# Expert weights in smaller loads, and more filler matmuls in the front of a vision-transformer block on eight cores

## The chip, the cores and the metric

The kernel runs on the 8 NeuronCores of one Trainium2 chip, two dies of four cores. Each core has a matmul engine (TensorE, "PE"), a vector engine (VectorE, "DVE"), a scalar engine (ScalarE, "ACT"), a general engine (GpSimd, "POOL"), a queue for transfers (SyncE, "SP") and 16 DMA engines. Every core runs the same program on two of the sixteen images; nothing is exchanged between cores. The metric is the device time in microseconds of the slowest core.

## What is computed

Patches are embedded, passed through a retention-like attention and then through a mixture of experts, all in float32. Cut to what matters:

```python
# x: 16 images of 3x112x112 -> 49 patches of 768 values each, D = 128
x = patches @ W_patch + b_patch + pos_embed
K0 = sum((x @ W_spinor + b_spinor) ** 2)
x_enh = ((x @ W_coord + b_coord) @ W_embed + b_embed) * K0 + x
h = (layernorm(x_enh) * ln_gamma + ln_beta) @ W_out + b_out
h = h + attn(layernorm(h))      # 8 heads, decay gamma**(i-j), group norm per head
x2 = layernorm(h)
probs = softmax(x2 @ Wr)        # 64 experts, the best 6 of each token, renormalised
out = x2 + sum(swiglu(x2, sWg[e], sWu[e], sWd[e]) for e in range(2))              # shared
out = out + sum(swiglu(x2, Wg[e], Wu[e], Wd[e]) * gate[:, e] for e in range(64))  # all 64
h = h + out
# swiglu(x, wg, wu, wd) = silu(x @ wg) * (x @ wu) @ wd, every matrix 128x128
```

## The kernel before

Each core holds 98 tokens (2 images of 49) as the columns of 128x98 tiles. It computes all 66 experts (2 shared, 64 routed) densely for its tokens and multiplies the result of each by its gate, so it reads all 66 x 3 weight matrices, 13 MB, into the tile raw_w, which has room for all of them.

The order of every engine's work is written out by hand, one block an engine, with semaphores between them.

SP (L251 to L264) loads embed_in (the patches and W_patch) in two parts, then the second part of mats, and waits for the second part of embed_in. Then it issues the expert loads, one `dma_start` for each entry of LOADS (L47): sixteen of four experts and one of two. Each has its own semaphore in_experts. A load of four experts has a row of 4 x 384 x 4 = 6,144 bytes for each of the 128 partitions.

PE (L575 to L767) has two stages. The *front* (L593 to L705) runs from the embedding products (L589, six chunks of 128) through the attention (L670 to L686), its group norm (L693) and the second layer norm (L705). It is a chain: nearly every product waits for VectorE or ScalarE, which wait for the product before. In the gaps `keep_clock(name)` (L581) issues FILL[name] products of a constant 128x128 bf16 tile with itself into a corner of PSUM that nobody reads; L584 is the line of all of these *fillers*. They compute nothing. FILL (L60) has their numbers: 40 ahead of the first embedding product ("start"), which waits for the first part of embed_in at L594, and 66 in eleven gaps behind it.

The *experts* (L707 to L767) follow: for each unit of five or so experts the gate and up products (gate_up, L712), and four units later the down products (down, L726). Both issue through `product` (L707), which splits each into two halves of 64 columns, L709 and L710. Ahead of the first expert of a load the engine waits for that load's semaphore (L715). The first four experts are multiplied ahead of the router product (L747); the gates are spread over the partitions at L759. ScalarE does silu (L399), VectorE the product with the up result (L549), GpSimd the product with the gate (L321).

The weights of the last load are needed by the units at the end. The output goes out with one transfer at L263.

Of the kernel before, what the change touches and what calls it, by code (L numbers as in the profile page):

```python
# [43 lines left out]
SIZES = [SHARED + FIRST_ROUTED] + [UNIT] * 11 + [3, 2, 2]  # L44
UNITS = [list(range(sum(SIZES[:n]), sum(SIZES[:n + 1]))) for n in range(len(SIZES))]
assert sum(SIZES) == ALL_EXPERTS
LOADS = [4] * 16 + [2]  # L47
LOAD_START = [sum(LOADS[:i]) for i in range(len(LOADS) + 1)]
assert LOAD_START[-1] == ALL_EXPERTS
RING = 3  # L50
# [6 lines left out]
BY_TOKEN = 2  # L57
TOKEN_BANK = GATE_BANKS[len(UNITS) % RING]

FILL = dict(start=40, half=8, spin=1, k0=7, t=2, v0=12, sd1=2, keys=4, stats=5, groups=20, att=4, norm=1)  # L60


def columns(*widths):
# [18 lines left out]
def build(nc, embed_d, mats_d, gn_d, coord_d, spare_d, experts_d, out):  # L82
    with ExitStack() as ctx:
        def sb(name, shape, dt=F32):
            return ctx.enter_context(nc.sbuf_tensor(name, shape, dt))

        def sem(name):
            return ctx.enter_context(nc.semaphore(name))
# [47 lines left out]
        sd1 = sb("sd1", [DIM, IMAGES, PAD])  # L136
# [48 lines left out]
        in_coord, in_first, in_second, in_gn = (sem(f"in_{n}") for n in ("coord", "first", "second", "gn"))  # L185
        in_experts = [sem(f"in_experts{i}") for i in range(len(LOADS))]
        out_stored = sem("out_stored")
# [32 lines left out]
        def real(padded):  # L220
            return padded[:, :, 0:SEQ]
# [30 lines left out]
        def _(sp):  # L252
# [5 lines left out]
            sp.wait_ge(in_embed[-1], 16)  # L258
            for i in range(len(LOADS)):
                es = slice(LOAD_START[i], LOAD_START[i + 1])  # L260
# [315 lines left out]
        def _(pe):  # L576
# [4 lines left out]
            def keep_clock(name, bank=7):  # L581

                for _ in range(FILL[name]):
                    mm(ps[:, bank, 384:512], filler, filler, start=True, stop=True)  # L584
# [35 lines left out]
            mm(ps[0:SPINOR, 1, 0:TOK], embed_in[:, E_SPIN], xT[:], start=False, stop=True).then_inc(p_spin, 1)  # L620
            mm(ps[:, 7, 0:TOK], w_man[:, 0:DIM], xT[:], start=True, stop=True).then_inc(p_man, 1)  # L621
            mm(ps[:, 3, 0:TOK], center[:], xT[:], start=True, stop=False)
            pe.wait_ge(a_spin, 1)
            mm(ps[:, 5, 0:TOK], ones[0:SPINOR, :].broadcast_to([SPINOR, DIM]), spin_sq[:], start=True,  # L624
               stop=True).then_inc(p_k0, 1)
# [21 lines left out]
            pe.wait_ge(v_h, 1)  # L647
            pe.wait_ge(g_wq, 2)
            mm(ps[:, 1, 0:TOK], wq_one[:, 0, :], real(hid_h), start=True, stop=True).then_inc(p_q, 1)  # L649
            pe.wait_ge(a_hsq, 1)  # L650
            mm(ps[:, 6, 0:TOK], mean_all, real(h_sq), start=False, stop=True).then_inc(p_var1, 1)
            mm(ps[:, 2, 0:TOK], wq_one[:, 1, :], real(hid_h), start=True, stop=True).then_inc(p_q, 1)
# [20 lines left out]
            pe.wait_ge(v_hscaled, 1)  # L673
            pe.wait_ge(g_hgn, 1)
            mm(ps[:, 7, 0:TOK], center[:], h_gn[:], start=True, stop=False)
            pe.wait_ge(a_own, IMAGES)
            pe.wait_ge(a_v, 1)
            for t in range(TILES):
# [21 lines left out]
            norm = att_norm[:].rearrange("p i s -> p (i s)")  # L700
# [115 lines left out]
```

## Time and profile before

| | us |
|---|---|
| median of 3 runs | 74.18 (73.5 to 74.85) |
| the profiled execution, its own time | 74.74 |
| span of its slowest core (core 5) | 72.7 |
| span of its fastest core (core 2) | 64.6 |
| PE busy on core 5 | 64.8 |
| DVE, ACT, POOL busy on core 5 | 30.7, 18.0, 20.5 |
| bytes moved by core 5 | 14.22 MB in 3166 packets |

The profile shows one execution. A span is the time from a core's first to its last instruction, and times in it count from that core's own start. The page is that of the slowest core; the other views can be asked of each. PE's busy time says little here, because fillers are counted and because the ends of matmuls are modelled. A float32 product appears as two matmuls (x2), each with a weight load (PEld). The granted clock is a share of 2.4 GHz.

### The profile page before, as it was taken

How to read it: one execution, taken by the hardware profiler on the slowest of the kernel's cores; microseconds unless marked ns; L12 is line 12 of the kernel's file. 1: busy time of each engine (PE TensorE's matmuls, PEld its weight loads, DVE VectorE, ACT ScalarE, POOL GpSimd, SP SyncE). 2: the span in 40 equal slices, each digit the busy share in tenths (PEclk: the TensorE clock that was granted, in tenths of full speed). 3: DMA queues.
4: the chain of work that ended last, by engine and by line, in shares of the span. 5: the costliest groups of instructions: out<-in, count | busy, mean ns of one | idle time of the engine just before them, and what ended most of it. 6: DMA issues, size and time to landing. Idle time of an engine off the chain costs nothing.

```text
span 72.7 us, 2384 instructions; the slowest of 8 cores (64.6 to 72.7 us)
## 1 busy us (share of the span) xinstructions
PE 64.8 (89%) x1042; PEld 60.3 (83%) x1042; DVE 30.7 (42%) x91; ACT 18.0 (25%) x43; POOL 20.5 (28%) x34
## 2 busy tenths in 40 slices
PE   5980999999999999899989993997999999999970
PEld 5970999768999967798969983996999999999940
DVE  4400400110207552525659975076173376384130
ACT  0700001031102566542913330303113303322100
POOL 5800230000000300002055976052432652476300
DMA  0794129999999999999999999999200000000001
GB/s 0 161 219 151 41 54 331 220 223 294 311 294 352 320 308 304 328 342 346 337 298 359 318 320 348 321 378 392 94 0 9 0 0 14 0 0 9 0 0 28
DMA packets 3166, 14.22 MB, mean 196 GB/s; under 512 B 360, under 2 KB 843, under 8 KB 3156
## 3 DMA queue, kind: packets, MB, share of 16 engines
q1 hardware_dynamic: 2992, 13.98, 61.2%
q10 hardware_dynamic: 164, 0.09, 0.8%
q8 instruction: 8, 0.13, 0.7%
q14 instruction: 2, 0.02, 0.1%
HBM read 14.02 MB, written 0.05 MB: 194 GB/s over the span
## 4 chain that ended last, share of the span: by engine, by line
PE 82%; DMA 9%; issue 4%; DVE 2%; ACT 0%; DVEq 0%
PE ps L709 35%; PE ps L710 13%; DMA embed_in<-in_embed 9%; PE ps L584 6%; PE ps L589 4%; PE ps L759 1%; PE ps L617 1%; PE ps L682 1%; PE ps L621 1%; PE ps L627 1%; PE ps L624 1%; PE ps L601 1%; PE ps L605 1%; PE ps L649 1%; PE ps L642 1%
## 5 line engine op out<-in xcount | busy, mean ns | idle before, releaser
L710 PE MATMUL ps<-x2T,raw_w 128*64 128x98 f32 x248 | 28.8, 248 | 1.2 <-issue 1.2
L709 PE MATMUL ps<-x2T,raw_w 128*64 128x98 f32 x248 | 28.9, 248 | 0.3 <-issue 0.3
L709 PEld LDWEIGHTS ps<-x2T,raw_w 128*64 128x64 f32 x248 | 23.2, 136 | 2.7 <-issue 2.7
L710 PEld LDWEIGHTS ps<-x2T,raw_w 128*64 128x64 f32 x248 | 23.3, 136 | 0.0
L321 POOL TENSOR_TENSOR gated<-hid,spread 128x490 f32<-128x490 f32 (+2 forms) x14 | 14.4, 1032 | 15.2 <-DVE hid L549 15.1
L710 PE MATMUL ps<-gated,raw_w 128*64 128x98 f32 x124 | 18.1, 247 | 0.6 <-issue 0.6
L709 PE MATMUL ps<-gated,raw_w 128*64 128x98 f32 x124 | 18.0, 247 | 0.0
L549 DVE TENSOR_TENSOR hid<-silu,ps 128x490 f32<-128x490 f32 (+3 forms) x15 | 8.9, 597 | 12.5 <-ACT silu L399 12.5
L399 ACT ACTIVATE silu<-ps 128x490 f32<-128x490 f32 (+2 forms) x14 | 7.5, 532 | 23.9 <-PE ps L710 23.9
L710 PEld LDWEIGHTS ps<-gated,raw_w 128*64 128x64 f32 x124 | 12.9, 137 | 0.0
L709 PEld LDWEIGHTS ps<-gated,raw_w 128*64 128x64 f32 x124 | 12.9, 137 | 0.0
L584 PE MATMUL ps<-const-bfloat16-1.0 128*128 128x128 bf16 x106 | 11.7, 281 | 0.8 <-PEq L809 0.8
L560 DVE STREAM_TRANSPOSE spread<-ps 128x640 f32<-128x640 f32 (+2 forms) x15 | 11.0, 741 | 0.9 <-PE ps L759 0.9
L584 PEld LDWEIGHTS ps<-const-bfloat16-1.0 128*128 128x128 bf16 x106 | 10.2, 133 | 1.1 <-issue 0.8
L589 PE MATMUL ps<-embed_in 128*128 128x98 f32 x12 | 3.1, 435 | 2.1 <-DMA embed_in<-in_embed 2.1
L589 PEld LDWEIGHTS ps<-embed_in 128*128 128x128 f32 x12 | 2.8, 330 | 2.4 <-DMA embed_in<-in_embed 2.4
L301 POOL TENSOR_SCALAR h_gn<-h_scaled,vectors 128x98 f32<-128x98 f32 x1 | 0.6, 581 | 13.9 <-DVE h_scaled L465 13.9
L305 POOL TENSOR_TENSOR residual<-h2T,x2T 128x98 f32<-128x98 f32 x1 | 0.4, 393 | 8.8 <-DVE x2T L523 8.8
L331 ACT ACTIVATE w_man<-ps 128x129 f32<-128x129 f32 x1 | 0.3, 281 | 8.6 <-PE ps L606 8.6
L428 DVE TENSOR_REDUCE w_sum<-mats 128x1 f32<-128x128 f32 x1 | 0.3, 286 | 4.7 <-DMA mats<-in_mats 4.7
L316 POOL TENSOR_TENSOR gated<-hid,rstd 128x392 f32<-128x392 f32 x1 | 0.9, 947 | 3.4 <-DVE hid L549 3.4
L295 POOL COPY wq_one<-mats 128x64 f32<-128x64 f32 x2 | 0.4, 236 | 5.3 <-DMA mats<-in_mats 5.3
(186 smaller groups left out, 78.5 us busy)
## 6 DMA issues: line engine op xcount, KB each, us to landing
raw_w<-in_experts SPq DMA_DIRECT2D x16, 768.0 KB, 20.1
embed_in<-in_embed SPq DMA_DIRECT2D x1, 452.0 KB, 6.5
raw_w<-in_experts SPq DMA_DIRECT2D x1, 384.0 KB, 24.4
embed_in<-in_embed SPq DMA_DIRECT2D x1, 253.5 KB, 6.8
mats<-in_mats SPq DMA_DIRECT2D x1, 226.0 KB, 6.9
mats<-in_mats ACTq DMA_DIRECT2D x1, 65.0 KB, 6.7
out_t<-out_sb SPq DMA_DIRECT2D x1, 49.0 KB
coord<-in_coord ACTq DMA_DIRECT2D x1, 18.2 KB
```

What stands on the lines that cost most here:

```text
L316: link(nc.gpsimd.tensor_tensor(target, source, rstd2[:].unsqueeze(1).broadcast_to([128, size, TOK]), ALU.mult))
L321: nc.gpsimd.tensor_tensor(target, source, gates, ALU.mult).then_inc(g_gated, 1)
L399: nc.scalar.activation(silu[:, n % RING, unit_cols(n)], source, ACT.Silu).then_inc(a_silu, 1)
L549: nc.vector.tensor_tensor(hid[:, n % HID_RING, unit_cols(n)], silu[:, n % RING, unit_cols(n)], ps[:, UP_BANKS[n % RING], unit_cols(n)], AL ...
L560: nc.vector.transpose(spread[:, n % SPREAD_RING, 0:size * DIM], by_token.rearrange("p b e -> p e b").unsqueeze(3) .broadcast_to([128, size ...
L584: mm(ps[:, bank, 384:512], filler, filler, start=True, stop=True)
L589: ins = mm(ps[:, 0, 0:TOK], chunk[:, TOK:], chunk[:, 0:TOK], start=(k == 0), stop=(k == KCHUNKS - 1))
L601: mm(ps[:, 6, 0:96], coord[0:1, W_BOUT], one_row.broadcast_to([1, 96]), start=False, stop=False)
L605: mm(ps[:, 1, 0:DIM], coord[0:COORD, W_CT], coord[0:COORD, W_MAN], start=True, stop=True)
L617: mm(ps[:, 2, 0:DIM + 1], center[:], w_og[:], start=True, stop=True).then_inc(p_cog, 1)
L709: mm(out_ap[0:COLS], weights[:, 0:COLS], moving, start=start, stop=stop)
L710: return mm(out_ap[COLS:], weights[:, COLS:], moving, start=start, stop=stop)
```

## The change

It does three things. The expert loads have two experts each instead of four, except for the first, which keeps four. The fillers ahead of the first embedding product become 56 instead of 40. The fillers in the gaps of the front get new numbers, and three new places: "sq", "hsq" and "scores".

```diff
-LOADS = [4] * 16 + [2]
+LOADS = [4] + [2] * 31
@@
-FILL = dict(start=40, half=8, spin=1, k0=7, t=2, v0=12, sd1=2, keys=4, stats=5, groups=20, att=4, norm=1)
+FILL = dict(start=56, half=6, spin=5, sq=4, k0=6, t=3, v0=15, hsq=3, sd1=4, keys=5, scores=3, stats=8, groups=28, att=6,
+            norm=1)
@@
             mm(ps[:, 3, 0:TOK], center[:], xT[:], start=True, stop=False)
+            keep_clock("sq", 4)
             pe.wait_ge(a_spin, 1)
@@
             mm(ps[:, 1, 0:TOK], wq_one[:, 0, :], real(hid_h), start=True, stop=True).then_inc(p_q, 1)
+            keep_clock("hsq", 3)
             pe.wait_ge(a_hsq, 1)
@@
             mm(ps[:, 7, 0:TOK], center[:], h_gn[:], start=True, stop=False)
+            keep_clock("scores", 6)
             pe.wait_ge(a_own, IMAGES)
```

On TensorE, at the start of the front (const-bfloat16-1.0 is the fillers' tile), before:

```order
L584 MATMUL ps<-const-bfloat16-1.0 128x128 x40
L589 MATMUL ps<-embed_in 128x98 x4
L600 MATMUL ps<-mats 128x96
L601 MATMUL ps<-coord 128x96
L603 MATMUL ps<-coord,gn 128x48
L604 MATMUL ps<-coord,gn 128x48
L605 MATMUL ps<-coord 128x128
L606 MATMUL ps<-coord 128x1
L584 MATMUL ps<-const-bfloat16-1.0 128x128 x8
L589 MATMUL ps<-embed_in 128x98 x2
```

and of the change, where the lines stand one lower:

```order
L585 MATMUL ps<-const-bfloat16-1.0 128x128 x56
L590 MATMUL ps<-embed_in 128x98 x4
L601 MATMUL ps<-mats 128x96
L602 MATMUL ps<-coord 128x96
L604 MATMUL ps<-coord,gn 128x48
L605 MATMUL ps<-coord,gn 128x48
L606 MATMUL ps<-coord 128x128
L607 MATMUL ps<-coord 128x1
L585 MATMUL ps<-const-bfloat16-1.0 128x128 x6
L590 MATMUL ps<-embed_in 128x98 x2
```

Sixteen fillers have come ahead of the first embedding product, two have gone from behind the weight products; nothing else moved here.

On TensorE, further on, from the product of the first layer norm's variance (enh_sq) to the keys (bk_diag), before:

```order
L644 MATMUL ps<-enh_sq,mean_eps_col 128x98
L584 MATMUL ps<-const-bfloat16-1.0 128x128 x12
L649 MATMUL ps<-hid_h,wq_one 128x98
L651 MATMUL ps<-h_sq,mean_col 128x98
L652 MATMUL ps<-hid_h,wq_one 128x98
L654 MATMUL ps<-hid_h,mats 128x98
L655 MATMUL ps<-mats,hid_h 128x128
L584 MATMUL ps<-const-bfloat16-1.0 128x128 x2
L659 MATMUL ps<-sd,bk_diag 128x98
```

and of the change:

```order
L646 MATMUL ps<-enh_sq,mean_eps_col 128x98
L585 MATMUL ps<-const-bfloat16-1.0 128x128 x15
L651 MATMUL ps<-hid_h,wq_one 128x98
L585 MATMUL ps<-const-bfloat16-1.0 128x128 x3
L654 MATMUL ps<-h_sq,mean_col 128x98
L655 MATMUL ps<-hid_h,wq_one 128x98
L657 MATMUL ps<-hid_h,mats 128x98
L658 MATMUL ps<-mats,hid_h 128x128
L585 MATMUL ps<-const-bfloat16-1.0 128x128 x4
L662 MATMUL ps<-sd,bk_diag 128x98
```

The products keep their order; the fillers ahead of them are more, and three stand where none stood, between hid_h's first product and that of h_sq.

On SP, all transfers, before:

```order
L256 DMA embed_in<-in_embed 128x904
L256 DMA embed_in<-in_embed 128x507
L257 DMA mats<-in_mats 128x452
L261 DMA raw_w<-in_experts 128x1536 x16
L261 DMA raw_w<-in_experts 128x768
L263 DMA out_t<-out_sb 98x128
```

and of the change:

```order
L257 DMA embed_in<-in_embed 128x904
L257 DMA embed_in<-in_embed 128x507
L258 DMA mats<-in_mats 128x452
L262 DMA raw_w<-in_experts 128x1536
L262 DMA raw_w<-in_experts 128x768 x31
L264 DMA out_t<-out_sb 98x128
```

The order of the weights is the same; they come in 32 transfers instead of 17.

## Rows read from the trace of the kernel before

**Rows 1.** Cores view: span of each core, and its mean granted clock.

```profile
core 2: 64.6 us, clock 0.974
core 3: 71.8 us, clock 0.905
...
core 5: 72.7 us, clock 1.000
core 6: 70.1 us, clock 0.927
core 7: 66.0 us, clock 1.000
```

**Rows 2.** TensorE timeline, the first embedding products of cores 0, 3 and 6.

```profile
5.74 1.13 PE L589 MATMUL ps<-embed_in 128*128 128x98 f32 x8 [1.00 <-DMA embed_in<-in_embed]
...
6.73 1.13 PE L589 MATMUL ps<-embed_in 128*128 128x98 f32 x8 [1.77 <-DMA embed_in<-in_embed]
...
6.36 1.13 PE L589 MATMUL ps<-embed_in 128*128 128x98 f32 x8 [1.31 <-DMA embed_in<-in_embed]
```

**Rows 3.** TensorE timeline of core 5: start, length, then idle time before and its releaser.

```profile
0.83 4.43 PE L584 MATMUL ps<-const-bfloat16-1.0 128*128 128x128 bf16 x40 [0.83 <-PEq L809]
7.36 2.03 PE L589 MATMUL ps<-embed_in 128*128 128x98 f32 x8 [2.10 <-DMA embed_in<-in_embed]
...
21.88 1.49 PE L584 MATMUL ps<-const-bfloat16-1.0 128*128 128x128 bf16 x12
...
33.41 0.34 PE L747 MATMUL ps<-mats,x2T 128*98 128x64 f32 x2
```

**Rows 4.** TensorE timeline of core 7 through the front.

```profile
5.37 1.13 PE L589 MATMUL ps<-embed_in 128*128 128x98 f32 x8
...
9.49 0.22 PE L584 MATMUL ps<-const-bfloat16-1.0 128*128 128x128 bf16 x1
9.64 0.33 PE L620 MATMUL ps<-xT,embed_in 128*4 128x98 f32 x2
...
13.58 0.86 PE L584 MATMUL ps<-const-bfloat16-1.0 128*128 128x128 bf16 x12
14.40 0.46 PE L649 MATMUL ps<-hid_h,wq_one 128*128 128x98 f32 x2
...
20.13 1.33 PE L584 MATMUL ps<-const-bfloat16-1.0 128*128 128x128 bf16 x20
21.75 0.43 PE L701 MATMUL ps<-att_norm,center_gn 128*128 128x98 f32 x2 [0.28 <-DVE att_norm L511]
...
24.48 0.34 PE L747 MATMUL ps<-mats,x2T 128*98 128x64 f32 x2
```

**Rows 5.** Windows of core 3: busy us of PE, PEld, DVE, ACT, POOL; clock; DMA.

```profile
12.00:18.00 6.00, 6.00 (x29) 4.50 (x29) 1.11 (x5) 0.87 (x3) 0.00 (x0) 0.50 1.00 292
```

**Rows 6.** Waits view of TensorE: core 7, then core 5 (total, times, longest).

```profile
PE ps L710 <- issue: 4.2, 3, 1.5
...
PE ps L710 <- issue: 1.8, 2, 1.2
...
PE ps L709 <- issue: 0.3, 1, 0.3
```

**Rows 7.** TensorE timeline of core 7 among the experts, two stops.

```profile
35.58 0.24 PE L710 MATMUL ps<-x2T,raw_w 128*64 128x98 f32 x1 [1.23 <-issue]
...
42.60 0.24 PE L710 MATMUL ps<-gated,raw_w 128*64 128x98 f32 x1 [1.41 <-issue]
```

**Rows 8.** Windows of core 5, between two stops and after the stream.

```profile
44.90:50.30 5.40, 5.40 (x128) 5.35 (x128) 1.98 (x3) 1.16 (x2) 1.35 (x2) 1.00 1.00 361
...
61.90:67.00 5.10, 5.10 (x128) 5.10 (x124) 2.88 (x7) 1.33 (x3) 3.11 (x4) 1.00 0.01 3
```

**Rows 9.** Page of core 5: GB/s in slices; queue (packets, MB, share); loads (KB, us to landing).

```profile
GB/s 0 161 219 151 41 54 331 220 223 294 311 294 352 320 308 304 328 342 346 337 298 359 318 320 348 321 378 392 94 0 9 0 0 14 0 0 9 0 0 28
...
q8 instruction: 8, 0.13, 0.7%
...
raw_w<-in_experts SPq DMA_DIRECT2D x16, 768.0 KB, 20.1
```

## The prediction

> **What bounds the kernel now.** I read the cores view first, because the time is that of the slowest of eight cores. Equal programs end between 64.6 and 72.7 us [rows 1]: the two slowest shown are cores 5 and 3. The profiled execution took 74.74 us, so 2.0 us lie outside the span of core 5; the median of the runs, 74.18 us, is 0.8% lower. My sum is made against 74.74.
>
> Second, the TensorE timeline of core 5 through the front (everything ahead of the experts), laid beside that of core 7. On core 5 the 40 fillers end at 5.26 us, the engine stands idle 2.10 us until the embedding data land, and the front then takes from 7.36 to 33.41 us, 26.05 us [rows 3]. On core 7 there is no such idle time and the same piece takes from 5.37 to 24.48 us, 19.11 us [rows 4]. The difference, 6.9 us, is clock. Twelve fillers take 1.49 us on core 5 and 0.86 us on core 7. Twelve are eleven intervals and the length of the last one (about 0.31 and 0.23 us), so one filler more costs 1.18 / 11 = 107 ns at 1.2 GHz and 0.63 / 11 = 57 ns at 2.4 GHz. The clock recorded for core 5 reads 1.000 [rows 1], but its durations are those of the lower level, so I go by durations there. Core 3 shows the fall in the record itself: idle 1.77 us ahead of the first product, products still fast (1.13 us for eight), then a granted clock of 0.50 from 12 to 18 us [rows 2, 5]. Core 6 lost it after 1.31 us of idle time, core 0 kept it after 1.00 us [rows 2].
>
> Third, what stops TensorE among the experts. The waits view gives 4.2 us on core 7 and 1.8 + 0.3 us on core 5 as "issue", waits for nothing that the profile shows [rows 6]. Their places tell more: matmuls resume at 35.58 and 42.60 us after idle times of 1.23 and 1.41 us, 7.02 us apart [rows 7]. Between two such stops lie 128 matmuls and 128 weight loads; once the weights have landed the same count takes about 5.2 us and no stop comes [rows 8]. The page has an instruction queue that carried 8 packets of 0.13 MB, 16 KB each, for 0.7% of 16 engines' span: 0.007 x 16 x 72.7 / 8 = 1.0 us a packet [rows 9]. So I read the stops as TensorE's next block of code coming late while the expert stream fills the DMA engines (share 1.00 against 0.02) [rows 8]. The stream itself is not late: it is over in slice 29 of 40, about 52 us, with 20 us of work left [rows 9].
>
> **The change part by part.** *Start fillers, 40 to 56.* On a core that gets its data late they stand in idle time. Sixteen more cost 16 x 107 ns = 1.7 us or 16 x 57 ns = 0.9 us, so core 5's idle time shrinks from 2.10 us to 0.4 to 1.2 us. Core 3, which was near full speed at its last fillers, goes from 1.77 to 0.9 us, and core 6 from 1.31 to 0.4 us. All but the far end for core 5 lie under the 1.00 us that core 0 survived. I take it that core 5 keeps the full clock: -6.9 us. The bounds are 0 (it falls as before) and -6.9. On an early core the fillers delay the first product to 0.83 + 56 x 0.107 = 6.8 us at the latest. The work after it is that of core 7, 66.0 - 5.4 = 60.6 us, less its stops of 4.2: 56.4 us. It ends no later than 63.2 us before the other terms and stays behind core 5.
>
> *The front's gaps.* Between the first embedding product and the experts stand 66 fillers, and 97 afterwards: 31 more, 1.8 us at 57 ns if none were hidden, 0 if all were. From core 7's timeline [rows 4], gap by gap: "half" loses two (-0.1). "spin" follows a filler after 0.15 us and is bound by TensorE itself, so four more cost 0.2, and the four of "sq" the same; "sd1" two for 0.1; "t" and "keys" one each, 0.1 together. "v0" ends its issue at 14.22 us and the next product starts at 14.40, so of three more about one shows, 0.1, and of the three of "hsq" another 0.1. "groups" has an idle time of 0.28 us behind it plus the last filler's own length, 0.23 us, which together hold eight more but for 0.05; "stats" and "scores" hide for the same reason, because their next product waits for VectorE. "att" shows 0.1. The sum is -0.1 (half) + 0.4 (spin, sq) + 0.1 (sd1) + 0.1 (t, keys) + 0.2 (v0, hsq) + 0.1 (groups, rounded up) + 0.1 (att) = 0.9 us, and with 0.1 for changing between filler and product at the two new places, +1.0 us. What hides the rest is a chain on VectorE and ScalarE; if that cover were gone the term would be 1.8.
>
> *Loads of two experts.* Bytes and order stay; 17 loads become 32, each row of a partition 3,072 instead of 6,144 bytes. SP has nothing behind them but the output, so 15 more issues hide; a load lands 20.1 us after its issue [rows 9], so each would have to be issued much later than now to be missed. What can change is how long the next block of code waits for its turn. Under the stream one round from stop to stop takes 7.0 us on core 7, of which 1.0 us is the packet's own transfer, so at most 6.0 us can be waiting; and since 5.2 to 5.4 us without a stop suffice when the engines are free, at least 1.6 us is [rows 7, 8]. Half a load halves that part if the code waits for whole loads: 7.0 becomes 6.2 or 4.0 us, in the middle 5.1. Under about 5.4 us no stop is left. I take 0.3 us in all as left on core 5, of 2.1: -1.8 us. The bounds are 0 (the wait does not depend on the load) and -2.1. The 47 added matmuls also move the block borders 47 matmuls ahead in the program; that shifts the stops and removes none.
>
> The Trainium skill has a rule that speaks against this term: "Runtime: NRT & Kernel Launch", section "Instruction fetch mechanics", says that code is refilled in 16 KiB blocks of 256 instructions and that crossing a border is mostly hidden. The count in [rows 8] agrees, 128 + 128; the cost does not, 4.2 us on core 7. By the rule there would be nothing to win here and the sum would be 68.8 us; by the rows it is 67.0. "DMA: Bandwidth & Descriptors", section "Queues, rings and completion order", says that an engine changes between queues only at packet borders, which is how a smaller load could let the code in sooner; no row shows the queues at that grain.
>
> The sum on core 5: 72.7 - 6.9 - 1.8 + 1.0 = 65.0 us of span, and with 2.0 outside it **67.0 us**. Checked from core 7's side: 7.36 + 56.4 + 1.0 + 0.3 = 65.1.
>
> **The rivals.**
> *The stops stay.* The code waits for its turn by bytes or by time, not by the load. For it: no row has another load size. Against it: the stops vanish as soon as the stream does. Then 67.0 + 1.8 = 68.8 us, and up to 69.6 where the late core has stops like core 7's.
>
> *The clock is still lost on the latest core.* Data that land later than 7.4 us in another execution, or a core that reaches 2.4 GHz early and so finishes its fillers early (at 57 ns each), leave more than 1.3 us idle again. For it: 1.2 us is the far end of my own bound for core 5, between core 0's 1.00 and core 6's 1.31. Against it: three of three losers come under 1.2. Nothing of the 6.9 comes back, and the 31 fillers cost up to 3.3 us at 107 ns, half of it if they hide as at full clock: 74.7 - 1.8 + 1.7 = 74.6 us, 76.2 with none hidden, and about 71 if the denser front brings the clock back in half the time.
>
> *The stream becomes the bound,* which is slower than before. A load has a fixed part f that the next one does not hide; 15 more loads make the stream 15 f longer. It now ends at 52 us; the last gate and up products would stand at about 58 us of the new timeline, with 7 us behind them (downs of the last units, the sum, the output). So it decides only from f = 0.4 us, and is slower by over 2% from f = 1.0: 52 + 15 + 7 + 2 = 76 us. Against it: a load lands 20.1 us after its issue [rows 9], so some eight stand in line at a time and begin without a pause, and the slices just before the end move 378 and 392 GB/s while the load of two is among them [rows 9].
> The Trainium skill states the rule behind this rival: "DMA: Bandwidth & Descriptors", section "Rules for kernel authors", wants at least 1 MiB in a DMA, and both sizes lie under it, the new one at 384 KB further. The trace so far does not bear it out: loads of 768 KB keep the engines at a share of 1.00.
>
> **How the numbers follow.** The forecast has a chance of 0.65, with a range of its own of 65.3 to 68.3 us (fillers 0 to 1.8, stops 0 to 1.0, data landing up to 1 us earlier in other runs). The stops stay: 0.17. The clock is lost on the latest core: 0.15, of which 0.05 comes back partly and is still faster by over 2%, 0.07 lies within 2%, 0.03 above. The stream binds: 0.03. Two per cent is about what a measurement of this kernel can tell from no change: 72.7 to 75.7 us. Faster 0.65 + 0.17 + 0.05 = 0.87, same 0.07, slower 0.03 + 0.03 = 0.06. The range is 65.3 to 70.5 us: it leaves out what is above in the second and third rival, 0.12, and some 0.05 below.
>
> **What would show it.** In the cores view no core should be above 66 us, and the spread of 8 us should shrink to about 4. Eight embedding products should take 1.1 us on every core, and the front from them to the router product (L751 in the new numbering) about 20 us on each. Waits of TensorE for "issue" should come to under 1 us on a core; if 128-matmul stops of over 1 us remain, the load size was not their cause. The DMA share should stay at 1.00 and the stream end before 53 us. The prediction is wrong if a core shows half-rate fillers after its embedding products, or idle time of more than 1.2 us ahead of them.

## The result, and the profile after

| | before | after |
|---|---|---|
| median on one chip | 74.22 us (4 runs, 73.5 to 74.85) | 70.04 us (4 runs, 68.94 to 72.91) |
| ratio, with 95% interval | 1 | 0.934 (0.920 to 0.947) |
| profiled execution, its own time | 74.74 us | 69.23 us |
| span of the slowest core | 72.7 us (core 5) | 67.4 us (core 1) |
| TensorE's "issue" waits, mean over 8 cores | 3.5 us | 2.8 us |

The kernel is faster, by 5.5 us in the profiled executions; 7.7 had been forecast (74.74 to 67.0). The ratio leaves disturbed executions out, two of the four after, in which one core had a lower granted clock (70.9 us of span at 0.928 and 68.9 us at 0.975).

The cores view after, which answers to [rows 1]:

```profile
core 0: 66.3 us, clock 1.000
core 1: 67.4 us, clock 1.000
core 2: 66.2 us, clock 1.000
core 3: 67.2 us, clock 1.000
core 4: 63.9 us, clock 1.000
core 5: 66.8 us, clock 1.000
core 6: 65.4 us, clock 1.000
core 7: 65.9 us, clock 1.000
```

The group of cores at 70 us and more is gone and the spread is 3.5 us instead of 8.1. But five cores stand above the 66 us that the forecast allowed.

The TensorE timeline of core 1, the slowest, through the front (as [rows 3, 4]; lines stand up to four lower):

```profile
0.83 5.89 PE L585 MATMUL ps<-const-bfloat16-1.0 128*128 128x128 bf16 x56 [0.83 <-PEq L813]
6.57 1.08 PE L590 MATMUL ps<-embed_in 128*128 128x98 f32 x8
...
21.97 1.81 PE L585 MATMUL ps<-const-bfloat16-1.0 128*128 128x128 bf16 x28
23.62 0.41 PE L705 MATMUL ps<-att_norm,center_gn 128*128 128x98 f32 x2
...
26.35 0.34 PE L751 MATMUL ps<-mats,x2T 128*98 128x64 f32 x2
```

The fillers end at 6.72 us by the model, the products follow without idle time, eight of them take 1.08 us, and the router product comes 19.78 us after them. On the eight cores this piece takes 19.78 to 19.84 us. Before it took 19.11 at full clock and 26.05 us on core 5 [rows 3, 4]. So the clock is kept on every core of this execution, and the new gap fillers cost 0.7 us. The 28 fillers of "groups" now end just as their product starts: the idle time of 0.28 us in [rows 4] is used up.

The waits view of TensorE on the same core (total, times, longest), as [rows 6]:

```profile
PE ps L713 <- issue: 2.2, 2, 1.7
PE ps L714 <- issue: 1.6, 1, 1.6
```

That is 3.8 us in three stops, where 0.3 had been forecast. Two of them on core 7, as [rows 7]:

```profile
40.63 0.30 PE L713 MATMUL ps<-x2T,raw_w 128*64 128x98 f32 x1 [1.00 <-issue]
...
47.60 0.24 PE L714 MATMUL ps<-x2T,raw_w 128*64 128x98 f32 x1 [1.37 <-issue]
```

They are 6.97 us apart; in [rows 7] it was 7.02. The round did not get shorter. And core 7's window behind the end of the stream (columns as in [rows 5, 8]: busy time of PE, PEld, DVE, ACT, POOL, then clock, DMA share, GB/s):

```profile
48.00:53.00 5.00, 5.00 (x125) 5.00 (x122) 2.85 (x4) 1.16 (x2) 2.05 (x2) 1.00 0.05 13
```

As in [rows 8], no stop is left once the weights have landed. The page of core 1, as [rows 9]:

```profile
GB/s 0 138 229 223 28 84 336 233 267 268 317 312 288 292 336 277 315 343 381 325 328 326 345 311 317 363 321 311 374 360 36 0 10 5 0 10 0 0 0 30
...
q8 instruction: 8, 0.13, 0.8%
...
raw_w<-in_experts SPq DMA_DIRECT2D x31, 384.0 KB, 15.1
```

The stream of halved loads moves as fast as before and ends in slice 30 of 40, about 51 us. A load lands 15.1 us after its issue, so many still stand in line.

### The profile page after: what moved, and what is told of

Its sections match the earlier page's. It is cut to its first block, busy times and chain, and to the rows that moved or that the text cites. A ratio compares the mean times of both kernels' runs of the same rounds, so it can differ in the third digit from the quotient of the medians.

```text
span 67.4 us, 2497 instructions; the slowest of 8 cores (63.9 to 67.4 us)
## 1 busy us (share of the span) xinstructions
PE 60.3 (90%) x1089; PEld 57.1 (85%) x1089; DVE 30.7 (46%) x91; ACT 18.0 (27%) x43; POOL 20.4 (30%) x34
## 4 chain that ended last, share of the span: by engine, by line
PE 89%; issue 6%; DVE 1%
PE ps L713 37%; PE ps L585 17%; PE ps L714 15%; PE ps L590 2%; PE ps L763 2%; PE ps L686 1%; PE ps L634 1%; PE ps L618 1%; PE ps L689 1%; PE ps L678 1%; PE ps L629 1%; PE ps L622 1%; PE ps L626 1%; PE ps L602 1%; PE ps L673 1%
## 5 line engine op out<-in xcount | busy, mean ns | idle before, releaser
L585 PE MATMUL ps<-const-bfloat16-1.0 128*128 128x128 bf16 x153 | 13.9, 251 | 0.8 <-PEq L813 0.8
L400 ACT ACTIVATE silu<-ps 128x490 f32<-128x490 f32 (+2 forms) x14 | 7.5, 533 | 25.7 <-PE ps L714 25.7
L585 PEld LDWEIGHTS ps<-const-bfloat16-1.0 128*128 128x128 bf16 x153 | 12.3, 117 | 1.1 <-issue 0.8
L590 PE MATMUL ps<-embed_in 128*128 128x98 f32 x12 | 1.7, 279 | 0.0
(186 smaller groups left out, 68.9 us busy)
## 6 DMA issues: line engine op xcount, KB each, us to landing
raw_w<-in_experts SPq DMA_DIRECT2D x31, 384.0 KB, 15.1
```

What stands on the lines that cost most here:

```text
L400: nc.scalar.activation(silu[:, n % RING, unit_cols(n)], source, ACT.Silu).then_inc(a_silu, 1)
L590: ins = mm(ps[:, 0, 0:TOK], chunk[:, TOK:], chunk[:, 0:TOK], start=(k == 0), stop=(k == KCHUNKS - 1))
```

## The experiments

There were two questions. The first was which of the three edits brings the gain. My theory was that the 56 start fillers bring all of it; the rivals were the gap fillers and the load size. The second was what makes the stops: the size of a load, or the amount of data that stands in line ahead of the code. Every experiment below is timed beside the kernel before on the same chip (medians 75.45, 74.21 and 74.76 us in the three groups). Where a ratio is given, it is to that.

### The parts of the change, each alone

**e1_start**: before, with 56 start fillers only.

```diff
-FILL = dict(start=40, half=8, spin=1, k0=7, t=2, v0=12, sd1=2, keys=4, stats=5, groups=20, att=4, norm=1)
+FILL = dict(start=56, half=8, spin=1, k0=7, t=2, v0=12, sd1=2, keys=4, stats=5, groups=20, att=4, norm=1)
```

> The kernel before with 56 instead of 40 fillers ahead of the first embedding product, nothing else. Theory (the idle time ahead of that product costs the clock of the front): every core runs its embedding products in 1.1 us, no core spends over 21 us from them to the router product, and the time falls from 74.2 to about 69 us, ratio 0.93. Rival (the gaps further on matter as much): some core still falls to 1.2 GHz in the front, ratio 0.96 or more.

Median 71.68 us of 4 (69.28 to 72.15) against 75.45 before, which is 0.95 of it and lies between the two ratios of the expectation. The profiled execution, 69.28 us, is the fastest of the four. Timeline of its core 2, the slowest at 67.3 us:

```profile
6.62 1.13 PE L589 MATMUL ps<-embed_in 128*128 128x98 f32 x8 [0.87 <-DMA embed_in<-in_embed]
...
25.73 0.34 PE L747 MATMUL ps<-mats,x2T 128*98 128x64 f32 x2
```

The front takes 19.11 us although the data came 0.87 us after the fillers' end, and on all eight cores it takes 19.06 to 19.28. One number in FILL brings the profiled execution to within 0.1 us of the whole change's. The other three are 2.4 to 2.9 us longer, and each has a core of 69.8, 69.7 or 70.2 us whose mean granted clock is 0.927, 0.927 or 0.908. No trace shows where these cores lost it, so that 56 start fillers alone keep the clock as often as the whole change does is not shown.

**e2_gaps**: the change's new gap fillers, but 40 at the start and loads of four.

```diff
-LOADS = [4] + [2] * 31
+LOADS = [4] * 16 + [2]
-FILL = dict(start=56, half=6, spin=5, sq=4, k0=6, t=3, v0=15, hsq=3, sd1=4, keys=5, scores=3, stats=8, groups=28, att=6,
+FILL = dict(start=40, half=6, spin=5, sq=4, k0=6, t=3, v0=15, hsq=3, sd1=4, keys=5, scores=3, stats=8, groups=28, att=6,
```

> The new filler numbers in the gaps of the front, but 40 fillers at the start and loads of four. Theory: a core whose data land late still loses the clock there; the denser gaps bring it back somewhat earlier, and cost 0.7 us on cores that keep it. Ratio 0.97 to 1.01. Rival (gaps do the work): ratio 0.95 or less, and the front never takes over 23 us.

Median 74.59 us of 4 (73.19 to 76.04) against 75.45: next to nothing. Four of eight cores lost the clock, after idle times of 1.47 to 2.01 us. Core 1 is the worst:

```profile
7.14 2.03 PE L590 MATMUL ps<-embed_in 128*128 128x98 f32 x8 [1.88 <-DMA embed_in<-in_embed]
...
34.09 0.34 PE L751 MATMUL ps<-mats,x2T 128*98 128x64 f32 x2
```

Its front takes 26.95 us. More fillers in the gaps don't bring a lost clock back sooner; the other three losers take 24.1 to 25.7 us.

**e3_fillers**: all of the change's fillers, loads of four.

```diff
-LOADS = [4] + [2] * 31
+LOADS = [4] * 16 + [2]
```

> The changed kernel with its fillers, but with the expert loads of four. If the load size is worth nothing, as the stops that remain in the changed kernel suggest (2 to 4 us a core, as before), the ratio is that of the change, 0.93, within 0.01. If loads of two do shorten the stops by a part, this is 1 us slower, ratio 0.95, with stops of 4 to 5 us.

Ratio 0.945 (0.924 to 0.966), median 70.27 us of 6; the whole change has 0.934 (0.920 to 0.947). TensorE's "issue" waits come to 2.8 us a core on average, to the tenth what they are with loads of two. The ratio alone does not part the two expectations (it is 0.011 from the change's, and 0.95 was the other one), but the stops do: they are not 4 to 5 us. So the change without its first part is the change, as far as these times can tell.

**e4_loads**: before, with loads of two only.

```diff
-LOADS = [4] * 16 + [2]
+LOADS = [4] + [2] * 31
```

> The kernel before with loads of two alone. If the load size is worth nothing: ratio 0.99 to 1.01, and stops of 2 to 5 us a core as before. My prediction's theory (the wait of the code is half as long): ratio 0.975 and stops under 1 us. A cost of the smaller rows would show as a stream that ends later than 52 us.

Ratio 1.015 (0.999 to 1.031): nothing is won, and a loss of up to 3% is not excluded. The "issue" waits are 3.7 us a core against 3.5 before. Waits view and two stops of core 7:

```profile
PE ps L710 <- issue: 2.6, 2, 1.4
PE ps L709 <- issue: 0.6, 1, 0.6
```

```profile
37.22 0.30 PE L709 MATMUL ps<-x2T,raw_w 128*64 128x98 f32 x1 [0.61 <-issue]
...
44.17 0.30 PE L710 MATMUL ps<-x2T,raw_w 128*64 128x98 f32 x1 [1.35 <-issue]
```

Again 6.95 us apart. With e3 this puts the load size out as a cause, from both sides.

### What makes the stops

**e9_halfstream**: the change, with only 16 of the 32 loads; the products of the later experts use the weights of e % 32, so the output differs. All of TensorE's work and code stay.

```diff
-            for i in range(len(LOADS)):
+            for i in range(16):
...
-                if e in LOAD_START:
+                if e in LOAD_START[:16]:
...
-                    ins = product(ps[:, banks[n % RING], slot(i)], raw_w[:, e, part * DIM:(part + 1) * DIM], moving,
+                    ins = product(ps[:, banks[n % RING], slot(i)], raw_w[:, e % 32, part * DIM:(part + 1) * DIM], moving,
...
-                hidden, weights = gated[:, n % GATED_RING, slot(i)], raw_w[:, e, 2 * DIM:]
+                hidden, weights = gated[:, n % GATED_RING, slot(i)], raw_w[:, e % 32, 2 * DIM:]
```

> The changed kernel, but only the first 34 experts are loaded (16 loads, over by about 29 us); the later products multiply the weights of slots 0 to 31 again, so 32 experts' results are not the reference's. Every product and every block of code stays. Theory (TensorE's code comes late because the expert stream fills the DMA engines): no stop of TensorE after 31 us, 128 matmuls in 5.4 us at every border, spans of 62 to 64 us. Rival (the stops belong to the places in the program, whatever the DMA engines do): stops of 1 to 2 us at the same matmuls as in the changed kernel.

65.5 us in a single execution. The waits view of core 0, the slowest at 63.5 us, has this for "issue", and on the seven other cores there is none:

```profile
PE ps L713 <- issue: 0.5, 1, 0.5
```

The code, its length and its borders are those of the change. What is gone is the stream in the second half, and the stops go with it: 2.8 us a core down to 0.1. That it is code that comes late is a reading, since the profile names no cause, but a second count supports it. Counted over matmuls and weight loads from a core's first, the stops of the kernel before stand behind numbers 684, 939, 1195 and 1450 and those of the change behind 939, 1194, 1449 and 1704, within one or two, on every core that stops there. The steps are 255 or 256, and the places in this count stay although the change puts 94 instructions (47 fillers and their weight loads) ahead of the experts.

**e6_load8**: the change, with loads of eight experts, 1,536 KB.

```diff
-LOADS = [4] + [2] * 31
+LOADS = [4] * 2 + [8] * 7 + [2]
```

> The changed kernel with loads of eight experts after the first two of four: rows of 12,288 bytes. If the wait for code goes by whole loads, it doubles against loads of four: one round from stop to stop takes 9 us or more, stops of 3 us and more, sums of 8 us a core. If it goes by bytes or time: rounds of about 7 us and sums of 2 to 4.5 us a core, as with loads of two and of four.

69.81 us in a single execution. "issue" waits 3.0 us a core, and 3.6 on the slowest (core 7, 67.9 us):

```profile
PE ps L713 <- issue: 3.6, 3, 2.2
```

Four times the size of the change's loads and the stops cost the same within 0.2 us. The wait is not for one load.

**e7_depth4**: the change, with at most four loads in line, 1.5 MB.

```diff
                 es = slice(LOAD_START[i], LOAD_START[i + 1])
+                if i >= 4:
+                    sp.wait_ge(in_experts[i - 4], 16)
                 sp.dma_start(raw_w[:, es, :], experts_d[:, es, :]).then_inc(in_experts[i], 16)
```

> The changed kernel, with SP waiting before each expert load for the landing of the one four before it, so that at most four loads of 384 KB stand in line instead of some twelve. If the code waits behind what stands in line on each DMA engine, the stops shrink to under 1 us a core and the time falls to about 67 us, ratio 0.90. If it waits for its share of engines that are busy anyway, the stops stay at 2 to 4 us and the ratio is 0.93 to 0.95; a stream that ends later than 55 us would say that four in line are too few to fill the engines.

Median 66.92 us of 4 (66.58 to 67.16), ratio 0.903 (0.894 to 0.912): faster than the change, whose interval lies wholly above. The spans lie between 62.0 and 64.7 us:

```profile
core 1: 62.0 us, clock 1.000
...
core 7: 64.7 us, clock 1.000
```

"issue" has 0.5 and 0.4 us on two cores and nothing on six. A window of core 7 in the middle of the stream:

```profile
43.00:48.00 5.00, 5.00 (x124) 5.00 (x122) 2.85 (x4) 1.16 (x2) 2.24 (x3) 1.00 0.96 265
```

TensorE is busy throughout while the stream still runs, at a DMA share of 0.96 and 265 GB/s; in the change the like window (core 7, 38 to 43 us) has a share of 1.00, 324 GB/s and 4.00 us of TensorE. A share under 1.00 is not needed for this. Core 0 of e7 has no stop at all, and this window:

```profile
43.00:48.00 5.00, 5.00 (x124) 5.00 (x122) 2.85 (x4) 1.11 (x3) 2.28 (x2) 1.00 1.00 303
```

The stream pays for the shorter line. It ends at 51 to 56 us, depending on the core. Core 4 waits 0.5 us for weights, and core 7 waits for weights instead of code:

```profile
PE ps L715 <- DMA raw_w<-in_experts: 0.8, 1, 0.8
```

**e8_depth2**: the same with two loads in line.

```diff
+                if i >= 2:
+                    sp.wait_ge(in_experts[i - 2], 16)
```

> The same with at most two loads in line. If the code waits behind what stands in line: no stops at all. The stream slows down: 13 MB at 384 KB each with a landing of 2 to 3 us for two loads end at 55 to 70 us, and from 58 us on TensorE waits for weights, so the span may rise to 68 to 75 us. If the line does not matter, stops of over 1 us remain while the stream runs.

85.67 us in a single execution, a larger cost than expected (a stream that ends by 70 us and spans of 68 to 75 us). The stream falls to about 170 GB/s and ends at 73 to 77 us. The slowest core, 3 (83.6 us):

```profile
PE ps L715 <- DMA raw_w<-in_experts: 13.7, 13, 2.0
```

No stop for code is left, and 13.7 us of waits for weights have come. The span is 18.9 us longer than e7's. The 5.2 us that the waits leave fit a lower clock: core 3 has a granted clock of 0.66 from 50 to 60 us and of 0.80 from 70 to 78 us. This is the other side of the same edit.

**e10_depth6**: six in line, 2.3 MB.

```diff
+                if i >= 6:
+                    sp.wait_ge(in_experts[i - 6], 16)
```

> The changed kernel with at most six loads of 384 KB in line. With four in line the stops for code were gone, but the stream ended at 52 to 57 us and two cores waited for weights (0.6 to 1.2 us). With six the stream should end by 54 us and no core wait for weights; the stops for code, which go with the line, stay under 0.5 us on most cores. Time 66.5 to 67.5 us, ratio 0.90 to 0.91. If the stops return in full (2 to 4 us a core), the line stops mattering already at six, and the ratio is 0.93.

A miss. I had thought six would give the stream more and the code enough. Ratio 0.937 (0.918 to 0.957), median 71.29 us of 6, as the change; the "issue" waits are back at 2.4 us a core, the DMA share at 1.00. Core 1, the slowest at 70.2 us:

```profile
PE ps L715 <- issue: 0.9, 1, 0.9
...
PE ps L716 <- issue: 0.8, 1, 0.8
```

```profile
7.30 1.13 PE L592 MATMUL ps<-embed_in 128*128 128x98 f32 x8 [0.43 <-DMA embed_in<-in_embed]
...
31.48 0.34 PE L753 MATMUL ps<-mats,x2T 128*98 128x64 f32 x2
```

This core lost the clock in the front with 56 start fillers and only 0.43 us of idle time: 24.18 us from product to router product. That explains this execution's 72.01 us, but not the stops, which the seven other cores have too.

**e11_four_depth4**: four in line, but loads of four, 3.1 MB.

```diff
-LOADS = [4] + [2] * 31
+LOADS = [4] * 16 + [2]
...
+                if i >= 4:
+                    sp.wait_ge(in_experts[i - 4], 16)
```

> Loads of four experts (768 KB) with at most four in line: the same number of loads in line as in the kernel without stops, but twice the bytes. If the wait for code goes by the bytes ahead of it on each engine, the stops are back at 1 to 3 us a core, and the ratio is 0.92 to 0.94. If it goes by the number of loads in line, they stay away: ratio 0.90 to 0.91.

Ratio 0.956 (0.940 to 0.973), median 70.23 us of 5; "issue" waits 3.1 us a core. The slowest, core 2 at 67.4 us:

```profile
PE ps L715 <- issue: 4.0, 3, 2.3
```

The same number of loads in line as e7, twice the bytes, and the stops are back. So it is not the number of loads. The stops go with the bytes in line, and the step lies between 1.5 MB (0.1 us a core) and 2.3 MB (2.4 us).

### Fillers once more

**e12_oldgaps_depth6** (56 at the start, the old gap numbers) and **e13_start72** (72 at the start, the new gap numbers), both with loads of two and six in line, as e10. In FILL,

```diff
-FILL = dict(start=40, half=8, spin=1, k0=7, t=2, v0=12, sd1=2, keys=4, stats=5, groups=20, att=4, norm=1)
+FILL = dict(start=56, half=8, spin=1, k0=7, t=2, v0=12, sd1=2, keys=4, stats=5, groups=20, att=4, norm=1)
```

is e12 against the kernel before, and

```diff
-FILL = dict(start=56, half=6, spin=5, sq=4, k0=6, t=3, v0=15, hsq=3, sd1=4, keys=5, scores=3, stats=8, groups=28, att=6,
+FILL = dict(start=72, half=6, spin=5, sq=4, k0=6, t=3, v0=15, hsq=3, sd1=4, keys=5, scores=3, stats=8, groups=28, att=6,
```

is e13 against the change.

> 56 fillers at the start and at most six loads of two in line, but the old filler numbers in the gaps. The front should take 19.1 instead of 19.8 us, so that this is 0.7 us faster than the same with the new gaps, unless a core loses the clock in a gap: with the old numbers two of eight cores ran a stretch of 3.4 us at 1.2 GHz at 20 us in the kernel before, worth 1.4 us. Ratio 0.89 to 0.91; if the gaps' fillers are needed to keep the clock, its times scatter more and its median is above that of the same line with the new gaps.

> 72 fillers at the start, new gaps, at most six loads of two in line. The last filler ends at 7.5 us at the latest (slow until the clock rises) and the embedding data land at 4.5 to 7.2 us, so nearly every core starts its products after the fillers, 0.5 to 1.5 us later than with 56. Ratio 0.90 to 0.92. If cores with idle time of about 1 us ahead of the products still lose the clock now and then with 56, the highest time of this kernel is lower than that with 56.

Both ratios lie above what was expected, as e10's did; the stops that six in line was to remove are there in both (3.1 and 2.2 us a core).

e12: ratio 0.941 (0.925 to 0.958); its front is 19.1 us, 0.7 shorter than e10's. Its 8 executions scatter from 69.03 to 77.76 us, and their median of 73.0 lies above e10's 71.29, which its expectation named as the sign that the gap fillers are needed. The trace does not bear that out for the profiled execution, 73.39 us: all eight fronts take 19.05 to 19.12 us, and core 7, the slowest at 71.4 us, has a lower clock only later, among the experts:

```profile
38.00:44.00 6.00, 6.00 (x123) 5.99 (x119) 2.00 (x3) 1.11 (x2) 2.18 (x2) 0.81 1.01 321
```

Two other executions, 73.91 and 72.61 us, have slowest cores at a mean clock of 0.929 and 0.928, as core 1 of e10 has (0.927); these have no trace.

e13: 0.953 (0.943 to 0.964), 4 executions from 69.64 to 70.28 us, the tightest with stops in it. Its highest time is lower than e10's 72.01, as expected; its products start later (6.55 to 7.36 us on the eight cores), the likely price. The ratios of e10, e12 and e13 overlap, so whether the new gap numbers are worth their 0.7 us stays open.

Over all profiled executions: with 40 start fillers (before, e2, e4) 11 of 24 cores ran most of the front at the lower clock, all after 1.31 to 2.54 us of idle time, and took 23.4 to 27.0 us for it. Four more (cores 1 and 2 of before, 0 and 2 of e4) took 20.5 us, with no idle time ahead of the first product and a granted clock of 0.72 from 18 to 24 us. With 56 or 72 (eleven kernels, 88 cores) one core ran most of it at the lower clock, the one of e10, and one of e13 lost part (21.3 us).

## Why the prediction was right, and where it was wrong

Span: 65.0 us forecast, 67.4 measured; time: 67.0 forecast, 69.23 in the profiled execution, 70.04 in the median. The direction and the range (65.3 to 70.5) held, and the excess of the profiled one has one main source. From the check on core 7's side, 65.1 us: + 3.5 (stops of 3.8 us instead of 0.3) - 0.3 (fillers 0.7 instead of 1.0) - 0.8 (products start at 6.57 instead of 7.36 us) = 67.5, against 67.4. From the slowest core before to the slowest after the measured terms are -6.9 (clock), +0.7 (gap fillers), -0.8 (earlier start) and +1.7 (stops of 3.8 us instead of 2.1), together -5.3, as 72.7 and 67.4 have it.

- **The clock, -6.9: the size was right, and it is the gain; the reason was right only in part.** The front of the slowest core went from 26.05 to 19.78 us, which is -6.9 + 0.7 within 0.1. The profiled execution of e1 has it with one number changed, e2 without that number does not. The data also came earlier in this execution, on no core after 6.75 us; in others they don't, and e1 and e3 show that the clock is kept then too (idle times up to 1.51 us). These idle times are the part that was misread. The prediction let core 5 keep the clock because its idle time would shrink to core 0's 1.00 us or so, but with 56 fillers cores kept it after 1.30 to 1.74 us. And core 5 had no high clock to keep: its 40 fillers took 4.43 us, about 107 ns each, and the first products 2.03 us, both of the lower level [rows 3]. In the change core 5 ran nearly all of 56 fillers at that level and the products at the higher one:

```profile
0.83 6.08 PE L585 MATMUL ps<-const-bfloat16-1.0 128*128 128x128 bf16 x56 [0.83 <-PEq L813]
6.75 1.08 PE L590 MATMUL ps<-embed_in 128*128 128x98 f32 x8
```

  So on such a core the sixteen fillers also keep the engine at work until the clock has risen.
- **The gap fillers, +1.0: right within its bounds, 0.7 measured** on every core. The reading gap by gap erred by 0.3.
- **The start fillers on an early core:** first product at 6.8 us at the latest, measured 5.51 to 6.75.
- **The stops, -1.8: the step that failed.** The step was "Half a load halves that part if the code waits for whole loads", round 7.0 to 5.1 us. The round measured 6.97 us. 384, 768 and 1,536 KB give 2.8, 2.8 and 3.0 us of stops a core (the change, e3, e6). The cause behind the step was well read, as far as the runs show: the stops are code that comes late under the stream (e9 takes the second half of the stream away, and the stops go; their places are 255 or 256 instructions apart). What was wrong is what the code waits behind. The traces say: behind data in line, up to some amount, not behind a single load. I had listed 0 as a bound and taken the middle between 0.8 and 3.0 us of relief with no row of another load size; the rival "The stops stay" named 68.8 us for just this, and it is what came (69.23). That the range held is owed to that rival: the forecast's own, 65.3 to 68.3 us, did not.
- **The small shift.** That 47 matmuls move borders "and removes none" was a little wrong too: 24 stops on the eight cores became 20, 3.5 us a core became 2.8. Five cores of the kernel before stopped behind instruction 684, for 5.5 us in all or 0.7 a core, which is nearly the whole difference; in the change no core does. e3, which has the shift without the loads, has none there either (18 stops), and e4, the loads without the shift, has six there (25 stops). With e1's 16 added matmuls three cores stop there (20 stops). Why the stop at this border goes when its place in the program moves ahead was not tested.
- **The rival of the lost clock** came in part: not in the profiled execution, but core 1 of e10 is such a core, and its idle time was 0.43 us, not over 1.3 as the rival wanted. The change's own execution of 72.91 us has a core of 70.9 us at a mean clock of 0.928, much like that core's 70.2 us and 0.927, so the rival probably came in one of its four; there is no trace of it. Its price, "nothing of the 6.9 comes back", was a bound: 24.2 - 19.8 = 4.4 us there.
- **The stream as the bound:** not from smaller loads (the stream ends at 51 us; e4's ratio is 1.015, 0.999 to 1.031), only with two loads in line (e8, 85.67 us).

For the stops, the Trainium skill's page "Runtime: NRT & Kernel Launch", section "Instruction fetch mechanics", calls the crossing of a 16 KiB border mostly hidden. e7 and the second half of e9 agree, with 0.1 us a core; the change, e4, e6, e10 and e11 do not, with 2.4 to 3.7 us. The rule holds here only while little data stands in line. In "DMA: Bandwidth & Descriptors", the section "Rules for kernel authors" asks for at least 1 MiB in a DMA. With a long line 384 KB cost nothing that can be seen: the change's stream ends at 51 us, that of the kernel before, in loads of 768 KB, at 52 us. The fastest complete kernel of this study, e7, is built on such loads; with two of them in line the stream fell to 170 GB/s.

What stays open: why code gets through at 1.5 MB in line and not at 2.3 MB. e7 has both a shorter line and a slower stream (265 to 315 GB/s in the windows of cores 0 and 7 from 38 to 53 us, against 316 to 342 in the change from 33 to 47 us), perhaps because the line runs empty on a DMA engine now and then, and no run parts the two. The share alone is not the answer: core 0 has 1.00 for 5 us without a stop. Five in line was not tried. That e7's 66.9 us is near the 67.0 predicted for the change is no proof of the sum: it has no stops, earlier data, and some waits for weights.

## What to carry to other kernels

When TensorE stops for "issue" every 128 matmuls and 128 weight loads while a long stream of weights loads, limit the bytes in line on the loading queue with a wait on an earlier load; here a line of four loads of 384 KB took 2.7 us of stops a core away, one of two starved the engine, and one of six did next to nothing. Look at the slowest of the cores by its front: sixteen cheap fillers ahead of data that come late on some cores were worth more than any other edit (5.5 us from the profiled execution of before to that of e1, against 2.5 from the change to e7). Where a term of a sum rests on a size that no row varies, its bounds are the forecast; the middle between them is no evidence.

## What had not been expected of the hardware

- The idle time ahead of the first product alone does not decide the clock. With 40 fillers ahead of it, the clock was lost on every core that idled for 1.31 us or more. With 56 it was kept after 1.51 us (e3), 1.74 us (e12), and in these two rows, core 3 of e7 and core 5 of e11, and lost once after 0.43 us (e10):

```profile
6.94 1.13 PE L592 MATMUL ps<-embed_in 128*128 128x98 f32 x8 [1.30 <-DMA embed_in<-in_embed]
```

```profile
7.06 1.13 PE L592 MATMUL ps<-embed_in 128*128 128x98 f32 x8 [1.55 <-DMA embed_in<-in_embed]
```

  My reading of the 56 as "less idle time" was therefore only part of it. What the engine did ahead of the idle time, 56 fillers instead of 40, seems to count too; no run varied that with the idle time held, and e10's core shows that neither makes it certain.
- A load of 384 KB landed 15.1 us after its issue with the whole stream in line, 7.5 us with six, 5.4 us with four and 4.2 us with two. The page's load rows of e7 and e8:

```profile
raw_w<-in_experts SPq DMA_DIRECT2D x31, 384.0 KB, 5.4
```

```profile
raw_w<-in_experts SPq DMA_DIRECT2D x31, 384.0 KB, 4.2
```

  The two loads more in line add 1.2 us, 0.6 each; by that, 4.2 - 2 x 0.6 = 3.0 us of a load do not depend on the line, which two loads in line can't hide and four nearly can (an estimate from the two rows). It holds for short lines alone: from four to six in line the two more add 2.1 us, 1.05 each.
